# Moving the first expert layer's routing into the first attention of a fused four-layer model

**Profiler page.** How to read it: one execution, slowest core, us unless ns; L and a number is a source line. 1 busy time by engine, 2 the same in 40 slices (tenths; PEclk the granted TensorE clock), 3 DMA queues, 4 the chain that set the end, 5 groups by cost and what they waited for, 6 DMA issues and landing times. The chain is left out here.

```text
span 3623.7 us, 48295 instructions
## 1 busy us (share of the span) xinstructions
PE 3054.8 (84%) x15206; PEld 1851.9 (51%) x15207; DVE 1685.2 (47%) x5190; ACT 1285.9 (35%) x3260; POOL 338.6 (9%) x365
## 2 busy tenths in 40 slices
PE   5879999999952699987888557888999969999799
PEld 3535555555532476654556334555666644444344
DVE  3545655555643322216777764443111126676521
ACT  0124444444410111115767323222222226566521
POOL 0000000000003100003110011221000031220000
PEclk8689999999975799998999779898999979899866
DMA  7076000000041211111000001401110110000000
GB/s 140 12 261 227 1 1 1 1 1 1 1 165 68 92 33 33 32 51 31 16 9 1 4 14 63 153 23 49 29 32 30 30 52 9 16 16 1 8 15 15
DMA packets 117451, 157.53 MB, mean 43 GB/s; under 512 B 11704, under 2 KB 101198, under 8 KB 116782
## 3 DMA queue, kind: packets, MB, share of 16 engines
q1 hardware_dynamic: 76957, 98.81, 8.3%
q10 hardware_dynamic: 31120, 34.85, 3.8%
q0 software_dynamic: 9216, 21.84, 1.9%
HBM read 84.21 MB, written 71.26 MB: 43 GB/s over the span
## 5 line engine op out<-in xcount | busy, mean ns | idle before, releaser
L800 ACT ACTIVATE a_s<-a_s,a_neg_max 128x333 f32<-128x333 f32 x384 | 216.8, 565 | 344.9 <-DVE a_neg_max L837 344.9
L2727 ACT ACTIVATE a_e<-psum_banks 128x999 f32<-128x999 f32 x256 | 252.4, 1003 | 127.9 <-PE psum_banks L2657 125.3
L1947 PE MATMUL psum_banks<-f_w_up,f2b_x_t 128*128 x784 | 242.1, 462 | 0.7 <-ACT f2b_x_t L1967 0.6
L837 DVE CUSTOM_DVE_ANT_0 a_s<-psum_banks,a_bias 128x333 f32<-128x333 f32 x384 | 177.9, 501 | 68.4 <-PE psum_banks L716 68.2
L1215 ACT ACTIVATE a_s<-a_s,a_neg_max 128x205 f32<-128x205 f32 (+2 forms) x384 | 192.9, 508 | 23.7 <-DVE a_neg_max L1254 23.7
L2771 DVE TENSOR_REDUCE a_den<-a_e 128x4 f32<-128x1332 f32 x96 | 147.0, 1537 | 95.1 <-ACT a_e L2727 94.9
L1947 PEld LDWEIGHTS psum_banks<-f_w_up,f2b_x_t 128*128 128x128 f32 x784 | 146.1, 191 | 74.8 <-issue 2.9
L1960 PE MATMUL psum_banks<-f_w_down,f0b_hid_t 128*128 x784 | 179.1, 382 | 2.2 <-ACT f0b_hid_t L1986 2.2
L1947 PE MATMUL psum_banks<-f_w_up,f0b_x_t 128*128 x392 | 178.3, 598 | 0.6 <-ACT f0b_x_t L1967 0.6
L727 PE MATMUL psum_banks<-ident,a_s 128*128 128x128 f32 (+1 forms) x1152 | 161.3, 277 | 16.8 <-ACT a_p_t L792 15.5
L727 PEld LDWEIGHTS psum_banks<-ident,a_s 128*128 128x128 f32 (+1 forms) x1152 | 136.7, 144 | 75.7 <-ACT a_p_t L792 29.1
(11 more groups left out here) (378 smaller groups left out, 5445.2 us busy)
## 6 DMA issues: line engine op xcount, KB each, us to landing
x_rows_dram<-h_stream SPq DMA_DIRECT2D x1, 21504.0 KB, 65.2
y_rows_dram<-h_stream SPq DMA_DIRECT2D x1, 21504.0 KB, 127.9
f_w_up<-f_wgu_dram SPq DMA_DIRECT2D x8, 1408.0 KB, 13.2
f_w_up<-f_w_dram SPq DMA_DIRECT2D x8, 1024.0 KB, 13.7
f_w_down<-f_w_dram SPq DMA_DIRECT2D x8, 1024.0 KB, 12.7
f0b_x<-x_rows_dram ACTq DMA_DIRECT2D x49, 128.0 KB, 2.1
y_rows_dram<-f0b_y ACTq DMA_DIRECT2D x49, 128.0 KB, 1.7
f2b_x<-x_rows_dram ACTq DMA_DIRECT2D x49, 128.0 KB, 2.1
```

Source lines behind the costliest of these rows:

```text
L800: last = nc.scalar.activation(part, part, ACT.Exp, bias=neg_max[:, g % 2, t, x:x + 1], scale=-1.0, accum_out=row_sum[:, g % 2, t, x:x + 1])
L837: last = nc.vector.tensor_tensor_reduce(out=s[:, g % 2, x, t, :], in0=psum[:, S_BANK + 2 * (f % 2) + x, 0:SEQ], in1=w.bias[:, 2 * c + x, o ...
L1947: last = nc.tensor.matmul(psum[:, u, 0:HALF], x_t[:, k, :], plan.w_up[:, bass.ds(e, 1), k, u * HALF:(u + 1) * HALF].rearrange("p a f -> p ...
L2727: nc.scalar.activation(e[:, g % 2, first:first + BANKS, :], psum[:, b:b + BANKS, 0:SEQ], ACT.Exp, scale=SCALE).then_inc(scores_drained, 1)
```

**Starting point.**

| what | before |
|---|---|
| time, median of 3 runs | 3616.89 us (3614.63 to 3621.85) |
| the profiled execution, its own time / its span | 3625.58 / 3623.7 us |
| mean granted TensorE clock | 0.893 |
| busy share of the span: TensorE / VectorE / ScalarE / GpSimd | 84% / 47% / 35% / 9% |
| first attention, from the first scores to its last residual | about 180 to 1041.6 us |
| sort stage of the first expert layer | 1041.6 to about 1207 us |
| its 49 blocks | 1207 to about 1615 us |

**Computes.**

```python
h = h + _L0_attn_ref(_layernorm(h), Wq, Wkv, Wo, bo, rel_emb)
h = h + _L0_ffn_ref(_layernorm(h), W1, b1, W2, b2, Wr, br)

def _L0_ffn_ref(input_emb, W1, b1, W2, b2, Wr, br):
    E = 8                                   # experts, D = 256, hidden 1024
    logits = jnp.einsum('bsd,de->bse', input_emb, Wr) + br
    route_w = jax.nn.softmax(logits, axis=-1)
    _, topk_idx = jax.lax.top_k(route_w, 2)
    mask = jax.nn.one_hot(topk_idx, E).sum(-2)
    routed = route_w * mask
    routed = routed / routed.sum(axis=-1, keepdims=True)
    h = jax.nn.relu(jnp.einsum('bsd,edh->ebsh', input_emb, W1) + b1[:, None, None, :])
    expert_out = jnp.einsum('ebsh,ehd->ebsd', h, W2) + b2[:, None, None, :]
    return jnp.einsum('bse,ebsd->bsd', routed, expert_out)
```

**Patch.**

- In the first attention, sample n-1 is normalized again, transposed ("rt"), routed and scattered while sample n is in the pipeline. The products go through the bank beside the scores; VectorE's routing steps and the normalization are put between its own work at fixed thirds; ScalarE's exponential and GpSimd's scatters likewise.
- The last sample's routing stands at the head of `stage_blocks`, where now all expert weights are loaded, each set with its biases. `stage_sort` without a shared expert is gone.
- In `stage_blocks` the up bias is no longer added by VectorE (a copy now) but by ScalarE's Relu, with a bias of one value per partition: 8 activations of 128 columns each take the place of 2 of 512.
- In the second expert layer (`stage_shared`) the same router functions are called in another order: the counts go behind the last gate product, `stats` and one more multiply go ahead of the choice, and the placing follows the last multiply.

```diff
 # stage_relative
-                  [("q", 3, 1), ("v", (2, 1), 0), ("k", 3, 1)],
-                  [("q", 4, 1), ("k", 4, 1)],
-                  [("q", 5, 1), ("v", (0, 0), 1), ("k", 5, 1)],
+                  [("q", 3, 1), ("v", (2, 1), 0), ("k", 3, 1), ("rt", 0, -1)],
+                  [("q", 4, 1), ("rt", 1, -1), ("k", 4, 1), ("logits", 0, -1)],
+                  [("q", 5, 1), ("v", (0, 0), 1), ("k", 5, 1), ("counts", 0, -1)],
...
+        OWNER = {"xt": "act", "q": "act", "k": "dve", "v": "act", "res": "dve", "rt": "act", "logits": "dve",
+                 "counts": "dve"}
...
+                for n in range(NS):
+                    if n:
+                        norm_routed.pool_rstd(pool, n - 1)
+                    if n + 2 < NS:
+                        add_bo(n + 2)
+                    if n:
+                        if n == 1:
+                            pool.wait_ge(x_cleared, 16)
+                        router.scatter(pool, n - 1, x_routed)
...
+                    elif kind == "rt":
+                        if j == 0:
+                            pe.wait_ge(norm_routed.xn_ready, NT * (n + 1))
+                        for t in range(NT):
+                            last = nc.tensor.transpose(psum[:, place(item), t * P:(t + 1) * P],
+                                                       x_routed[:, t, j * P:(j + 1) * P], ident[:, :])
+                    elif kind == "logits":
...
+                        last = router.pe_logits(x_t[:, (n + 1) % 2, :, :], place(item))
+                    elif kind == "counts":
+                        last = router.pe_counts(pe, n, place(item))
...
+                        if 1 <= n < NS and (c, t) == (6, 0):
+                            router.act_exp(act, n - 1)
...
+                        if 1 <= n < NS:
+                            if (c, t) == (3, 0):
+                                norm_routed.dve_stats(dve, h[:, n - 1, :, :], n - 1)
+                            if (c, t) == (3, 2):
+                                if n >= 2:
+                                    router.until_scattered(dve, n - 1)
+                                norm_routed.dve_apply(dve, x_routed, h[:, n - 1, :, :], n - 1)
+                            if (c, t) == (6, 0):
+                                router.dve_choose(dve, n - 1)
+                            if (c, t) == (6, 1):
+                                router.dve_gates(dve, n - 1)
+                            if (c, t) == (7, 0):
+                                router.dve_slots(dve, n - 1)
 # stage_shared (stage_sort before), VectorE
                     multiply(n, 0)
+                    dve.wait_ge(route_filled, 2 * n + 1)
                     router.dve_logits(dve, n, ROUTE_BANK)
                     multiply(n, 1)
+                    stats(n + 1)
+                    multiply(n, 2)
                     router.dve_choose(dve, n)
-                    multiply(n, 2)
-                    stats(n + 1)
                     multiply(n, 3)
                     apply(n + 1)
                     multiply(n, 4)
-                    router.dve_place(dve, n, ROUTE_BANK)
+                    router.dve_gates(dve, n)
                     multiply(n, FULL)
+                    dve.wait_ge(route_filled, 2 * n + 2)
+                    router.dve_rank(dve, n, ROUTE_BANK)
+                    router.dve_slots(dve, n)
 # stage_blocks, ScalarE
-                    nc.scalar.activation(hid_t[0:r, c:c + n, :], src.rearrange("p (c s) -> p c s", c=n),
-                                         ACT.Copy if GATED else ACT.Relu).then_inc(ht_ready, 1)
...
+                    if c == 0:
+                        e = expert_of(act, i + (-1))
+                    for j in range(n):
+                        last = nc.scalar.activation(hid_t[:, c + j, :], src[:, j * P:(j + 1) * P], ACT.Relu,
+                                                    bias=plan.b_up[:, bass.ds(e, 1), c + j])
+                    last.then_inc(ht_ready, 1)
 # stage_blocks, VectorE
-                        nc.vector.tensor_tensor(hid[:, half], psum[:, u, 0:HALF],
-                                                plan.b_up[:, bass.ds(e, 1), half].rearrange("p a f -> p (a f)"),
-                                                ALU.add).then_inc(hid_ready, 1)
+                        nc.vector.tensor_copy(hid[:, half], psum[:, u, 0:HALF]).then_inc(hid_ready, 1)
 # stage_blocks, the last sample
+        def dve_route(dve):
+            norm.dve_stats(dve, core.h[:, last, :, :], 0)
+            norm.dve_apply(dve, xn_last, core.h[:, last, :, :], 0)
+            dve.wait_ge(last_filled, DK + 1)
+            router.dve_logits(dve, last, DK)
+            router.dve_choose(dve, last)
+            router.dve_gates(dve, last)
+            dve.wait_ge(last_filled, DK + 2)
+            router.dve_rank(dve, last, DK)
+            router.dve_slots(dve, last)
+            router.dve_list(dve, plan)
```

More of the change, by code:

```diff
@@ L643, in thirds @@
         def thirds(g):
-            items = beside(g)
+            items = [x for x in beside(g) if x[0] != "counts"]
             cut = [-(-len(items) * x // NT) for x in range(NT + 1)]
-            return [items[cut[x]:cut[x + 1]] for x in range(NT)]
+            parts = [items[cut[x]:cut[x + 1]] for x in range(NT)]
+            parts[-1] += [x for x in beside(g) if x[0] == "counts"]
+            return parts
         with nc.Block() as block:
@@ L652, in _ @@
                 sp.wait_ge(w.bias_loaded, 16 * P // w.COPIES)
-                for dram in (x_rows, y_rows):
+                router.load(sp)
+                for dram, cleared in ((x_rows, x_cleared), (y_rows, y_cleared)):
                     sp.dma_start(dram.rearrange("(b p) d -> p b d", p=P),
-                                 h[:, NS, 0, :].unsqueeze(1).broadcast_to([P, Plan.ROWS_ALL // P, D])).then_inc(rows_cleared, 16)
-                sp.wait_ge(rows_cleared, 32)
+                                 h[:, NS, 0, :].unsqueeze(1).broadcast_to([P, Plan.ROWS_ALL // P, D])).then_inc(cleared, 16)
+                sp.wait_ge(y_cleared, 16)
             @block.gpsimd
@@ L661, in _, with add_bo @@
                 pool.wait_ge(w.loaded, 16 * w.n_loads)
-                for n in range(NS):
+                def add_bo(n):
                     norm.pool_rstd(pool, n)
@@ L668, in _ @@
                                             ALU.add).then_inc(bo_added, 1)
+                for n in range(2):
+                    add_bo(n)
+                for n in range(NS):
[7 more added lines that the diff above has]
+                        router.scatter(pool, n - 1, x_routed)
             @block.tensor
@@ L778, in drain_beside @@
                         dst, src = x_t[:, n % 2, j, :], psum[:, place(item), 0:PAD]
+                    elif kind == "rt":
+                        dst, src = x_t[:, (n + 1) % 2, j, :], psum[:, place(item), 0:PAD]
                     elif kind == "q":
@@ L858, in drain_beside @@
                         nc.vector.tensor_copy(k_t[:, j, :], psum[:, place(item), 0:SEQ]).then_inc(misc_drained["dve"], 1)
+                    elif kind == "logits":
+                        if n == 0:
+                            router.until_loaded(dve)
+                        router.dve_logits(dve, n, place(item))
+                        dve.sem_inc(misc_drained["dve"], 1)
+                    elif kind == "counts":
+                        router.dve_rank(dve, n, place(item))
+                        dve.sem_inc(misc_drained["dve"], 1)
                     else:
@@ L1502, in until_loaded, with pe_logits @@
         engine.wait_ge(self.loaded, 16 * len(self.loads))
-    def pe_logits(self, pe, n, x_t, bank):
-        if n:
-            pe.wait_ge(self.step, self.STEPS * (n - 1) + self.PLACED)
+    def pe_logits(self, x_t, bank):
         E = Plan.EXPERTS
@@ L1513, in pe_logits @@
                                                   start=(k == 0), stop=(k == DK - 1))
-        last.then_inc(self.logits_filled, 1)
+        return last
     def pe_counts(self, pe, n, bank):
@@ L1521, in pe_counts @@
                                    start=True, stop=True)
-        self.core.nc.tensor.matmul(self.core.psum[:, bank, self.WHOLE:self.WHOLE + size], self.ones[:, :], chosen,
-                                   start=True, stop=True).then_inc(self.counted, 1)
+        return self.core.nc.tensor.matmul(self.core.psum[:, bank, self.WHOLE:self.WHOLE + size], self.ones[:, :], chosen,
+                                          start=True, stop=True)
     def act_exp(self, act, n):
@@ L1576, in dve_choose, with dve_rank @@
         self.ordered(dve, nc.vector.tensor_tensor(self.prob[:, :, :], self.prob[:, :, :], self.per_token(self.inv), ALU.mult))
-    def dve_place(self, dve, n, bank):
+        assert self.at == self.STEPS * n + self.GATED
+    def dve_rank(self, dve, n, bank):
         nc, E, a = self.core.nc, Plan.EXPERTS, n % 2
@@ L1686, in stage_sort @@
         xt_filled, xt_copied = sem("xt_filled"), sem("xt_copied")
```

(61 more changed lines are left out.)

91 lines of the change are left out of this document (46 added, 45 removed).

**Outcome.** Change in run time: -1.6%.

| | before | after |
|---|---|---|
| median | 3619.37 us (4 runs) | 3562.35 us (4 runs, 3557.37 to 3568.62) |
| ratio after / before | | 0.984, 95% interval 0.9825 to 0.9855 |
| profiled execution, its own time / span | 3625.58 / 3623.7 us | 3561.91 / 3560.1 us |
| mean granted TensorE clock | 0.893 | 0.913 |

A forecast was written before the change was run, and what follows sets the result against it. The sort stage was taken as a serial chain, not work, and the attention before it as bound by TensorE. The terms -133 + 45 + 9 - 14 = -93 gave 3524 us, 8 times in 10 between 3485 and 3568.

The forecast's parts named there:

- direction: Whole kernel: faster by over 0.2% with chance 0.95, within 0.2% 0.02, slower 0.03.
- The chain that vanished: First attention's last residual to first block's matmul: only the last sample's chain stays, 40 us in place of 173, -133.
- The attention: First attention: seven samples' added routing costs 6 to 6.5 us each on TensorE, work and waiting, +45 us in all.
- The lump of 3 us: First attention: VectorE's choice as one piece, against slack of just over 1 us in a third of a step.
- its sentence on how the kernel could end slower: Attention: slower only if VectorE's lumps stalled seven samples by over 19 us each, a quarter of 80; about 3630 us, chance 0.03.
- The blocks: 49 expert blocks: ScalarE's copies grow from 1.1 to 2.1 to 2.4 us, slack little over 1; some 0.2 each, +9.
- The second expert layer: Its routing: TensorE's waits of up to 3.8 us a sample behind the placing shrink, though adds come later; -14 us.

**Why the prediction was right in direction and in its largest term, and wrong in the others.**

**The main cause.** The kernel got 57 us faster because the serial chain between the first attention and the first expert block shrank from 173.2 to 37.4 us: seven of the eight samples' normalization, router and scatter no longer stand there one after the other. It gained no more because 70 us were given back in the attention, where the seven samples are routed now, and 49 us in the 49 blocks, where ScalarE does the bias; a reordering in the second expert layer gave 42 us more. In sum -136 + 70 + 49 - 42 = -59 us, with 5 us elsewhere 64 us of the profiled spans. That 3524 us were forecast and 3562 measured is partly luck: the attention and the blocks cost 65 us more than forecast, and 36 us of it were hidden by gains that were not foreseen, 28 of them in the second expert layer, 3 in the chain and 5 elsewhere, so that the span fell 29 us short of the forecast.

**The chain that vanished: right.** The chain from the first attention to the first block was counted as one last sample of 40 us in place of 173. It took 6.9 us to the logits, 17.9 us to the end of the last scatter and 12.6 us to the first block's matmul, with weights loading at 346 GB/s beside it.

**The attention: right that VectorE's added steps would stall TensorE, too small by a third (45 us, 70 measured).** The estimate was 2.7 us of added TensorE work and 3.5 us of waiting a sample. Measured are 3.05 us of work and some 7 us of waiting and lower clock: with the choice, gates and slots left out for six samples, a sample fell from 110.6 to 105.8 us, of which 3.0 us are the steps themselves and 1.8 us the clock. The other 5.4 us of a sample without a fall of the clock (108.8 us, 100.4 before) are the 3.05 us of work and 2.3 us of further waits, mostly for the one PSUM bank that all side products share: where a routing product was put right behind another in the same third, TensorE waited 2.4 us until ScalarE had emptied the bank. With those products moved to other thirds the two steps concerned got 1.9 us shorter at full clock, but the kernel, at 3556.7 us, by no more than the measurement's uncertainty. Two things were not in the estimate: the bank's turns as a cost beside the lump's, and the clock. The lump of 3 us, which the estimate made the culprit, does cost 2.7 us in the part of the sample where it stands. But cutting it into pieces of at most 0.85 us, with the gates, counts and slots moved behind them, left the time at 3561.8 us: that part got 2.7 us shorter at full clock, and the parts that took what was moved 2.4 us longer.

Timeline of the changed kernel around the choice, from the bank's wait to the next fill:

```profile
509.94 0.43 ACT L823 ACTIVATE a_q_t<-psum_banks 128x333 f32<-128x333 f32 x1
...
510.42 0.55 PE L709 MATMUL psum_banks<-ident,a_x_routed 128*128 128x128 f32 x3 [2.43 <-ACT a_q_t L823]
...
524.08 0.17 DVE L1621 TENSOR_REDUCE f0r_total<-f0r_prob 128x3 f32<-128x24 f32 x1
...
526.67 0.18 DVE L1631 SCALAR_TENSOR_TENSOR f0r_chosen<-f0r_ahead,f0r_is_token 128x24 f32<-128x24 f32 x1
...
527.02 0.51 DVE L878 CUSTOM_DVE_ANT_0 a_s<-psum_banks,a_bias 128x333 f32<-128x333 f32 x1 [0.17 <-DVE f0r_chosen L1631]
...
528.00 0.57 ACT L838 ACTIVATE a_s<-a_s,a_neg_max 128x333 f32<-128x333 f32 x1 [4.03 <-DVE a_neg_max L878]
...
529.12 0.57 ACT L823 ACTIVATE a_v<-psum_banks 128x512 f32<-128x512 f32 x1
...
529.75 1.39 PE L723 MATMUL psum_banks<-a_x_t,a_w_k 128*128 128x333 f32 x4 [2.66 <-ACT a_v L823]
```

The stall reaches TensorE through ScalarE: the bias addition starts behind the choice, ScalarE's exponential, after 4.03 us of idling, behind the addition, ScalarE's emptying of the bank behind the exponential, and the next product behind that. The prediction also took 80 us for a sample, the length of a window, where a sample takes 100.4 us (the first scores stand at 216.6 us, and not at about 180); only its sentence on how the kernel could end slower rested on that.

**The blocks: the term was mis-sized, 49 us measured where 9 were forecast.** The prediction had the right chain (one block's output, its store, ScalarE's activations, the next down products), but took ScalarE's part for 2.1 to 2.4 us with the expert lookup and the slack for over 1 us. The eight activations alone took 2.18 us, and the start behind the store moved by 0.71 us, of which the register load is 0.29 us; with the lookup ahead of the wait it moved back by 0.62. The chain grew by 1.8 us, the period by 0.95, so the slack was 0.85 us. The period's 0.95 us are 46 us over 48 periods; the rest of the 49 stand ahead of the first output. Put back as two copies, without the bias, the period was 7.98 us again and the kernel took 3525.1 us; with only the lookup moved ahead of the wait it took 3533.3 us.

The Trainium skill, "ScalarE: Activation LUTs", section "What ACT_TABLE_LOAD costs", gives 280 ns plus 0.833 ns a column for an activation with its bias in a per-partition operand, 387 ns at 128 columns, and an overlap of 93 ns in a row of them. The trace agrees on the single one (383 ns mean of 392) and shows a closer row: eight in 2.18 us, where the page's figures would give an estimated 2.44 us; the measurement decides.

**The second expert layer: right in direction, a third of the size.** The wait of 3.8 us a sample was read, and a gain of 14 us was set against it. It fell to 0.9 us, in total from 28.4 to 7.4 us over eight samples. The missing half is the clock, which the step left out: in this stage it was granted 0.88 before and 0.97 after, and the same 816 matmuls kept TensorE busy for 215.1 and 194.7 us. Windows from the first such wait to the last sample, before and then after:

```profile
2276.00:2490.00 214.00, 188.29 (x715) 128.52 (x716) 84.68 (x316) 45.26 (x77) 47.22 (x49) 0.89 0.17 59
```

```profile
2250.00:2430.00 180.00, 172.64 (x742) 121.41 (x741) 89.73 (x338) 46.23 (x80) 46.45 (x48) 1.00 0.24 84
```

Before, beside each of the seven waits of 3.7 to 3.8 us in this stretch a fall to half clock begins, within 1.2 us of the wait's end, for 3.4 to 10.2 us; after, there is none beside the waits of 0.9 us. Timeline of the kernel before, behind one such wait, and of the kernel after, behind the same products of another sample:

```profile
2336.66 5.78 PE L1757 MATMUL psum_banks<-f2h_w_down,f_w_up 128*128 128x256 f32 x12 [3.82 <-DVE f_w_up L1834]
```

```profile
2354.13 3.05 PE L1830 MATMUL psum_banks<-f2h_w_down,f_w_up 128*128 128x256 f32 x12 [0.94 <-DVE f_w_up L1895]
```

The same twelve matmuls take 5.78 us behind a wait of 3.82 and 3.05 us behind one of 0.94. With only the order of the router's steps put back, the stage took 251.2 us and the kernel 3605.0 us, which settles that the order and not the earlier load of the shared weights gave the gain. The Trainium skill, "TensorE: Matmul & The Clock Gate", Part 1, gives the clock gate two states, 1.2 GHz when the array has been idle and 2.4 GHz when it is busy. The trace agrees: every stretch is granted 0.50 or 1.00, and the halves in this stage lie at the waits.

**What stays open.** Of the 2.3 us of a sample that are neither work nor the choice and its lump, 1.9 were turns in the bank; the remaining 0.4 were not taken apart. The same attention code took 887.4, 894.0, 894.0 and 897.0 us from its first scores to its last residual in four executions, with the clock at half for 44, 58, 58 and 68 us of it (825.0 and 27 us before the change); why the same waits let the clock fall in one sample and not in another is open. The 5 us gained elsewhere lie behind the second expert layer's routing, where executions of the changed kernel and its variants differ by up to 10 us (1115.7 to 1125.8).

**What to carry to other kernels.**

Work taken off a serial chain and put into a pipeline is not free just because the receiving engines show idle shares: here it cost half of what it saved, since VectorE's added steps held up the engines behind it in most of the places tried and all side products took turns in one bank. Price an added step by the slack of the very place it goes to, and add the clock: here each wait of TensorE of 3.8 us in the second expert layer had a stretch at half clock beside it, waits of 2.4 to 2.7 us in the attention had one in most samples, and with waits of 0.9 us there was none. In a loop, do a register lookup ahead of the wait that ends last, not behind it; moving one such lookup was worth 29 us here.

**What was not expected of the hardware.**

- A lookup of one value from SBUF into a register and an address made from it delayed ScalarE's first dependent activation by 0.71 us, although the load itself shows 0.29 us. With the lookup ahead of a wait, 0.09 us of that stayed.
- Behind waits of TensorE of 2.4 and 2.7 us, one or two in each sample of the attention, the clock fell in some samples and not in others: stretches of 3.4 or 6.8 us at 0.50, each beginning within 1.3 us of the end of such a wait, 34 us in all between 320 and 1000 us, where the kernel before shows 6.8 us. One whole sample with the same two waits shows none.
